# Second expert layer of a transformer block: results turned back to rows in the next expert's leaf

**Profiler page.** How to read it: one execution, slowest core, us unless ns; L and a number is a source line. 1 busy time by engine, 2 the same in 40 slices (tenths; PEclk the granted TensorE clock), 3 DMA queues, 4 the chain that set the end, 5 groups by cost and what they waited for, 6 DMA issues and landing times. The chain is left out here.

```text
span 2135.7 us, 22374 instructions
## 1 busy us (share of the span) xinstructions
PE 1689.2 (79%) x7560; PEld 1178.2 (55%) x7561; DVE 725.3 (34%) x1568; ACT 490.7 (23%) x1077; POOL 242.6 (11%) x277
## 2 busy tenths in 40 slices
PE   0786778877959997599994999899629777878682
PEld 0684656653325443577671444455428676778682
DVE  7915999928560033100003544234320000000002
ACT  1323444310002101122221343345212211122110
POOL 0002444402020000100001000122030000000003
PEclk9756888768979999699996999689759888989896
DMA  6003132110040100699934000000434534345403
GB/s 212 3 13 115 61 103 93 41 48 0 0 177 0 79 0 7 215 353 311 310 129 154 15 15 8 28 0 0 161 113 156 191 118 149 132 176 190 176 17 108
DMA packets 87685, 223.14 MB, mean 104 GB/s; under 512 B 11267, under 2 KB 24979, under 8 KB 77812
## 3 DMA queue, kind: packets, MB, share of 16 engines
q1 hardware_dynamic: 80366, 202.69, 27.2%
q0 software_dynamic: 7168, 18.45, 2.8%
HBM read 197.35 MB, written 23.76 MB: 104 GB/s over the span
## 5 line engine op out<-in xcount | busy, mean ns | idle before, releaser
L1693 PE MATMUL pair_ph<-g_XT,slot_W 128*128 128x240 f32 (+6 forms) x1024 | 202.0, 364 | 97.9 <-issue 97.9
L1693 PEld LDWEIGHTS pair_ph<-g_XT,slot_W 128*128 128x128 f32 x1024 | 188.6, 208 | 110.7 <-issue 99.7
L1704 PE MATMUL pair_py<-g_NY,slot_W 128*128 128x240 f32 (+6 forms) x1024 | 182.2, 340 | 0.5 <-issue 0.5
L1619 DVE TENSOR_SCALAR g_NY<-pair_py,pair_b2e 128x240 f32<-128x240 f32 (+6 forms) x32 | 13.9, 434 | 485.9 <-PE pair_py L1704 485.9
L1704 PEld LDWEIGHTS pair_py<-g_NY,slot_W 128*128 128x128 f32 x1024 | 171.5, 190 | 9.0 <-issue 0.7
L1655 ACT ACTIVATE g_NY<-pair_ph,pair_b1e 128x240 f32<-128x240 f32 (+6 forms) x128 | 55.5, 434 | 357.7 <-PE pair_ph L1693 357.7
L1452 PEld LDWEIGHTS ffn_ph<-g_XT,slot_W 128*128 128x128 f32 x1024 | 117.5, 195 | 4.2 <-issue 4.2
L1452 PE MATMUL ffn_ph<-g_XT,slot_W 128*128 128x125 f32 x1024 | 117.7, 278 | 0.4 <-ACT g_XT L1406 0.4
L1471 PE MATMUL ffn_py<-slot_W,g_XT 128*125 128x512 f32 x256 | 111.8, 594 | 0.6 <-issue 0.5
L1075 PE MATMUL mlp_py<-slot_W,mlp_HT 128*100 128x512 f32 x256 | 111.1, 592 | 0.7 <-ACT mlp_HT L1039 0.7
L1383 DVE TENSOR_TENSOR ffn_Y<-ffn_py,ffn_b2r 125x512 f32<-125x512 f32 x8 | 5.5, 691 | 247.9 <-PE ffn_py L1471 190.7
(11 more groups left out here) (352 smaller groups left out, 2571.3 us busy)
## 6 DMA issues: line engine op xcount, KB each, us to landing
slot_W<-in_e_w_dram SPq DMA_DIRECT2D x32, 4096.0 KB, 23.5
topk_CT<-in_ctxT_dram SPq DMA_DIRECT2D x8, 1083.0 KB, 9.5
slot_W<-in_W_dram SPq DMA_DIRECT2D x2, 4096.0 KB, 21.5
topk_CR<-in_ctx_dram SPq DMA_DIRECT2D x8, 960.0 KB
rows<-kern_zeros SPq DMA_DIRECT2D x6, 1024.0 KB
pair_XE<-rows SPq DMA_DIRECT2D x8, 768.0 KB, 4.5
results<-pair_Y POOLq DMA_DIRECT2D x8, 768.0 KB, 4.0
topk_Wf<-in_Wf_dram SPq DMA_DIRECT2D x8, 512.0 KB, 3.2
```

The lines of the kernel that those rows point to most:

```text
L1693: ins = pe.matmul(ph[:, f % 4, 0:w], W1[:, k, f * 128:(f + 1) * 128], XET[:, k, 0:w], start=k == 0, stop=k == KD - 1)
L1704: ins = pe.matmul(py[:, m % 2, 0:w], W2[:, f, m * 128:(m + 1) * 128], HT[:, f, 0:w], start=f == 0, stop=f == KF - 1)
```

**Timings so far.**

| | before |
|---|---|
| time, median of 3 runs | 2142.98 us (2141.19 to 2144.82) |
| profiled execution, its own time | 2137.45 us |
| its span in the profile | 2135.7 us |
| PE busy | 1689.2 us, 79% of the span |
| DVE busy | 725.3 us, 34% |
| ACT busy | 490.7 us, 23% |
| mean DMA rate | 104 GB/s |

**Reference program.**

```python
B, S, D, F, E, K = (2, 1024, 512, 2048, 8, 2)      # sizes of the weights: D, F, E
...
xe = jnp.zeros((e, C, d), dtype=xt.dtype)
xe = xe.at[idx1, pos1].add(xt * keep1[:, None])
xe = xe.at[idx2, pos2].add(xt * keep2[:, None])
h = jax.nn.gelu(jnp.einsum('ecd,edf->ecf', xe, W1) + b1[:, None, :], approximate=False)
ye = jnp.einsum('ecf,efd->ecd', h, W2) + b2[:, None, :]
out = ye[idx1, pos1] * (w1 * keep1)[:, None] + ye[idx2, pos2] * (w2 * keep2)[:, None]
```

**Patch.** The turn of an expert's results leaves its own leaf and is done in the next expert's leaf, behind the first two blocks of its products with W1; the last expert's is done behind the branch. It takes all four row blocks whatever the width; the third and fourth go to banks of `pt` in place of `ph`. VectorE's copies follow behind its branch and take four blocks too. Each of the two steps gets a counter of its own (`PZ`, `VZ`). The semaphores of the gathers are shared by the two expert layers.

```diff
         ph = c.ps("ph", [128, 4, 512])
         py = c.ps("py", [128, 2, 512])
         s_b, s_x, s_y = (c.sem(n) for n in ("biases_in", "rows_in", "rows_out"))
-        s_g = [c.sem(f"gathered{b}") for b in range(B)]
+        s_g = G.gathered
         s_free, s_out = c.sem("results_free"), c.sem("x_out")
 
         PT = Steps(c.sem("turned"), [f"t{k}" for k in range(KD)])
-        P = Steps(c.sem("products"), [f"h{f}" for f in range(KF)] + [f"y{m}" for m in range(KD)] + ["z"], ahead=1)
+        P = Steps(c.sem("products"), [f"h{f}" for f in range(KF)] + [f"y{m}" for m in range(KD)], ahead=1)
+        PZ = Steps(c.sem("results_turned"), ["z"], ahead=1)
         AT = Steps(c.sem("columns"), [f"t{k}" for k in range(KD)])
         A = Steps(c.sem("scalar"), ["b1"] + [f"h{f}" for f in range(KF)], ahead=1)
-        V = Steps(c.sem("vector"), ["b2"] + [f"y{m}" for m in range(KD)] + ["z"], ahead=1)
+        V = Steps(c.sem("vector"), ["b2"] + [f"y{m}" for m in range(KD)], ahead=1)
+        VZ = Steps(c.sem("result_rows"), ["z"], ahead=1)
         VG = Steps(c.sem("combined"), [f"x{n}_{b}" for b in range(B) for n in range(top)])
         block = c.block()
 
...
 
         def row_bank(n):
 
-            return py[:, n, :] if n < 2 else ph[:, n, :]
+            return py[:, n, :] if n < 2 else pt[:, n - 2, :]
 
         def level_of(eng, e):
             return eng.value_load(G.level[0:1, bass.ds(e, 1)], min_val=0, max_val=len(WIDTHS) - 1)
...
         @block.vector
         def _(dve):
             dve.sem_inc(V.sem, len(V.names))
+            dve.sem_inc(VZ.sem, 1)
             dve.wait_ge(s_b, 32)
+
+            def copy_results(e):
+                dve.wait_ge(s_free, e + 1)
+                dve.wait_ge(*PZ("z", e))
+                for n, r in enumerate(rows_of):
+                    ins = dve.tensor_copy(Y[0:r, n, :], row_bank(n)[0:r, :])
+                ins.then_inc(*VZ.done("z"))
+
             with dve.Fori(0, E) as e:
                 dve.wait_ge(*V(f"y{KD - 1}", e - 1))
                 dve.tensor_copy(b2e[:], b2c[:, bass.ds(e, 1), :].rearrange("p o m -> p (o m)")).then_inc(*V.done("b2"))
...
                         dve.wait_ge(*P(f"y{m}", e))
                         dve.tensor_scalar(YT[:, m, 0:w], py[:, m % 2, 0:w], b2e[:, m:m + 1], None,
                                           ALU.add).then_inc(*V.done(f"y{m}"))
-                    dve.wait_ge(s_free, e + 1)
-                    dve.wait_ge(*P("z", e))
-                    for n, r in blocks(w):
-                        ins = dve.tensor_copy(Y[0:r, n, :], row_bank(n)[0:r, :])
-                    ins.then_inc(*V.done("z"))
 
                 by_level(dve, level_of(dve, e), 0, len(WIDTHS), [(V, V.next)], rows)
+                copy_results(e)
             for b in range(B):
-                dve.wait_ge(s_g[b], 32)
+                dve.wait_ge(s_g[b], 16 + 32)
                 for n in range(top):
                     if n:
                         dve.wait_ge(*VG(f"x{n - 1}_{b}"))
...
                                            G.ident[0:r, 0:r])
                     ins.then_inc(*PT.done(f"t{k}"))
 
+            def turn_results(e):
+
+                pe.wait_ge(*V(f"y{KD - 1}", e - 1))
+                for n, r in enumerate(rows_of):
+                    for m in range(KD):
+                        ins = pe.transpose(row_bank(n)[0:r, m * 128:(m + 1) * 128], YT[:, m, n * 128:n * 128 + r], G.ident[:])
+                ins.then_inc(*PZ.done("z"))
+
             def expert(i, e, slot, last=False):
                 W1, W2 = slot.W1, slot.W2
 
...
                     pe.wait_ge(slot.s_w1, 16 * i + 16)
                     for f in range(KF):
                         if f == 2:
-
-                            pe.wait_ge(*V("z", e - 1))
+                            turn_results(e)
                         if f >= 4:
                             pe.wait_ge(*A(f"h{f - 4}", e))
                         for k in range(KD):
                             ins = pe.matmul(ph[:, f % 4, 0:w], W1[:, k, f * 128:(f + 1) * 128], XET[:, k, 0:w],
                                             start=k == 0, stop=k == KD - 1)
                         ins.then_inc(*P.done(f"h{f}"))
+                    pe.wait_ge(*VZ("z", e - 1))
                     if not last:
                         turn_rows(e + 1)
                     pe.wait_ge(slot.s_w2, 16 * i + 16)
                     pe.wait_ge(*A(f"h{KF - 1}", e))
                     for m in range(KD):
 
-                        pe.wait_ge(*(V(f"y{m - 2}", e) if m >= 2 else V("z", e - 1)))
+                        if m >= 2:
+                            pe.wait_ge(*V(f"y{m - 2}", e))
                         for f in range(KF):
                             ins = pe.matmul(py[:, m % 2, 0:w], W2[:, f, m * 128:(m + 1) * 128], HT[:, f, 0:w],
                                             start=f == 0, stop=f == KF - 1)
                         ins.then_inc(*P.done(f"y{m}"))
-                    pe.wait_ge(*V(f"y{KD - 2}", e))
-                    for n, r in blocks(w):
-                        for m in range(KD):
-                            if n == 0 and m == KD - 1:
-                                pe.wait_ge(*V(f"y{KD - 1}", e))
-                            ins = pe.transpose(row_bank(n)[0:r, m * 128:(m + 1) * 128], YT[:, m, n * 128:n * 128 + r], G.ident[:])
-                    ins.then_inc(*P.done("z"))
-
-                by_level(pe, level_of(pe, e), 0, len(WIDTHS), [(P, P.next), (PT, PT.next)], products)
+
+                by_level(pe, level_of(pe, e), 0, len(WIDTHS), [(P, P.next), (PT, PT.next), (PZ, PZ.next)], products)
 
             turn_rows(0)
             with pe.Fori(0, E // 2 - 1) as i:
...
                     expert(i, 2 * i + u, slot)
             for u, slot in enumerate(slots):
                 expert(E // 2 - 1, E - 2 + u, slot, last=u == 1)
+            turn_results(E)
 
         @block.gpsimd
         def _(pool):
...
             pool.memset(Y[:], 0.0).then_inc(s_free, 1)
             ye_v = ye.rearrange("(e r) d -> e r d", e=E)
             with pool.Fori(0, E) as e:
-                pool.wait_ge(*V("z", e))
+                pool.wait_ge(*VZ("z", e))
                 one = ye_v[bass.ds(e, 1)].rearrange("o r d -> (o r) d")
                 pool.dma_start(one[0:R * whole, :].rearrange("(n r) d -> r n d", n=whole), Y[:, 0:whole, :]).then_inc(s_y, 16)
                 if whole < NT:
...
         G.ident, G.eps = c.sb("ident", [128, 128]), c.sb("eps", [128, 1])
 
         G.here = c.sem("waits_met")
+        G.gathered = [c.sem(f"gathered{b}") for b in range(B)]
         G.mv, G.rs = c.sb("mv", [T, B, 2]), c.sb("rs", [T, 2, B])
         G.slot, G.wt = c.sb("slot", [T, 2, B], I32), c.sb("wt", [T, 2, B])
         G.far, G.level = c.sb("far", [1, 1], I32), c.sb("level", [1, E], I32)
```

More of the change, by code:

```diff
@@ L1530, in stage_pair_experts @@
     NX = 16 if whole == NT else 32
-    blocks = lambda w: [(n, min(128, w - 128 * n)) for n in range((w + 127) // 128)]
     w1, w2, xe, ye = I["e1_w1"], I["e1_w2"], G.xe1, G.ye1
```

**After the run.** The kernel now needs 0.63% less time.

The changed kernel takes 2130.06 us (median of 13 runs, 2123.62 to 2138.75) against 2144.67 us before (13 runs, 2136.31 to 2150.95): a ratio of 0.9937, 95% interval 0.9922 to 0.9952. It is faster by some 13 us at this ratio, 14.6 us by the medians, where about 10 us slower was forecast. The profiled execution has a span of 2125.7 us against 2135.7 us.

The account below looks back on a forecast made before the run. TensorE was taken to bound the kernel, through its products and the issue stretches between experts. Boundaries +7 us net, earlier branching -3.5 us and the end +7 us gave about +10 us: 2153 us, range 2136 to 2165.

Parts of the forecast that it names:

- how much the program gains by running ahead: At expert boundaries, TensorE's branching stays but starts earlier without the wait: estimated 0.5 us each, 3.5 us in all.
- the bias addition and the old turns leave the path: At seven expert boundaries, the addition, turns and hand-overs leave TensorE's path: 9 us, half a microsecond more at the first.
- the turns in the next leaf: In the next expert's leaf, 16 transposes take 2.4 us, adding 17 us; boundaries lose about 7 us net.
- the end: After the last expert: jump 4.3 us, turns 3 us, copies about 2.6 us, against 2.5 us now; grows by 7 us.
- The rival: At boundaries, VectorE's branching and store slow TensorE's code loading; without them each returns 3 us: 2132 us; chance of faster 0.17.

**Why the prediction was wrong.**

The prediction was about 10 us slower, 2153 us; the kernel took 2130.06 us against 2144.67 us, a ratio of 0.9937 (0.9922 to 0.9952).

**The main cause is the wait that no longer stands ahead of the branch.** In the kernel before, the last thing that TensorE did in a leaf (the code of one expert for one width) was to wait for VectorE's last bias addition and to turn the results. Its program could not reach the branch to the next expert before that. After the change nothing at the end of a leaf has to be waited for; the program hands out the last products and goes on to the branch while they run. At four of the seven boundaries between experts, the ones read for it, the first 16 KB packet of code comes 2.6 to 3.4 us before the last product ends; before the change it came within 0.4 us of the end of the last turn. Each of the seven stretches between experts in which TensorE only branches got shorter by 2.5 to 3.3 us, 92.3 to 72.0 us in all. With that wait alone put back into the changed kernel the stretches were 96.2 us and the time 2158.44 us, a ratio of 1.0078 to the kernel before. With 16 products added behind the wait in the kernel before, the stretches fell to 74.1 us, though the copies, the store and VectorE's branching stayed in them.

**The step that failed: how much the program gains by running ahead.** The prediction expected the branching to stay as long as it was and, without the wait, to start a little earlier. It put that at 0.5 us a boundary, 3.5 us in all, with no row behind the figure. The mechanism was right and its size wrong: it measured 2.9 us a boundary, 20.3 us. That one term turns +10 us into about -7 us, which is the wrong sign by itself.

**Right: the bias addition and the old turns leave the path.** The prediction took these off TensorE's path at seven boundaries, 9.5 us. In the trace before, the seven stretches from the last product to the end of the turns hold 9.4 us.

**Close: the turns in the next leaf.** The prediction put 17 us, seven times 2.4 us, by the turn of the incoming rows. The results turn in 1.74 us where the granted clock is 1.00, and in 15.4 us in all. That holds eight turns, since the first expert's leaf turns too, though there is nothing to turn yet; the prediction had overlooked this one.

**Mis-sized: the end.** For the last expert, whose results are turned behind the branch, the prediction put +7 us: 4.3 us for a jump in front of the last turns, 3 us for the turns and 2.6 us for the copies. The time from the last product to the last copy grew by 3.45 us, from 2.54 to 5.99 us. The jump does cost 3.89 us, seen in the kernel with the wait put back, where nothing hides it. In the changed kernel the running ahead hides most of it, and 1.09 us is left after the bias addition. The 16 turns then took 1.98 us; behind the jump that nothing hides they took 3.70 us, more than the 3 us put for them.

**The sum by the two traces:** -20.3 us of issue, -9.4 us of additions and old turns, +15.4 us of new turns, -1.0 us of products, +3.45 us at the end, together -11.9 us. Of the difference of the spans, -10.0 us, the rest is a later start of the first leaf (+2.5 us) and the part behind the last copy (-0.6 us: the last store ends 1.2 us sooner after its copies, the gather takes 0.7 us longer). The issue stretch ahead of the first leaf was 4.8 to 8.0 us in the five kernels profiled, in no order that the change explains, so we don't put the later start down to the change.

**The rival was right in direction and wrong in cause.** The prediction's way to a faster kernel was that VectorE's branching and the store of the results slow TensorE's code loading, and would give back 3 us a boundary when they moved. The boundaries gave back 2.9 us, but for the other reason; that the figure came out was luck. With both moved out of the stretch and TensorE's wait left in place, the kernel took 2142.35 us, a ratio of 0.9993 (0.9979 to 1.0006), and the stretches 90.0 us. VectorE's copies, and its way out of its own leaf, were still in the stretch there. But with the wait alone put back into the changed kernel, copies and store were out of it, and the stretches were 96.2 us. A number that fits does not settle the cause; a saving that is nearly the same at 9 us and at 18 us of branching pointed to one jump hidden in part, not to every jump made faster.

**What to carry to other kernels.**

Where an engine branches at run time, look at the last wait ahead of the branch: work behind that wait hides part of the branching, and a wait for another engine there exposes all of it. Move what needs the wait past the branch, even if it then costs more work; here 15.4 us of turns bought back 20.3 us of issue and 9.4 us of waits and old turns. Issue time ahead of a loop or branch in the chain of waits isn't fixed: see how long before the last product the first code packet comes.

**What the runs showed of the hardware.**

- A jump is dear in this program: 3.89 us from the last bias addition to the first turn, in the kernel with the wait put back, with the way out of the leaf in between, nothing queued, and one 16 KB packet of code in that time. The stretches between experts before come to 4.4 us a jump, by an estimate that counts the jumps in the program (92.33 us / 21). The Trainium skill gives about 51 ns for an unconditional branch and 108 ns for a compare and branch (Advanced Engine Details and Errata, Control Flow Timing). The 3.89 us here hold the whole way with the loading of code, and are, by an estimate from that page's figures, 36 to 76 times as long. The Trainium skill tells of that loading, too: code comes in 16 KiB blocks fetched in sequence, and a taken branch out of the loaded ones waits for a fetch (Runtime: NRT & Kernel Launch, Instruction fetch mechanics). The trace agrees, with three to seven 16 KB packets at each boundary between experts.
- How far TensorE's program runs ahead: the first packet came 3.4 us ahead of the last product at 0.231 us a product (29.53 us / 128), 2.8 us ahead at 0.204 us, so about 14 to 15 recorded products. In the kernel with the wait put back, the packet came about 1 us after the wait had ended; if that is the way from branch to packet, the program was, by estimate, some 19 products ahead, or 38 entries if each product's weight load counts as one. The Trainium skill gives TensorE's queue 64 entries (Advanced Engine Details and Errata, Engine Queue Depths). No run here shows that depth, nor what bounds the running ahead.
- What the clock does after a pause, at the last turns. The two views by stretch (window, us, busy time of PE, PEld, DVE, ACT, POOL, then granted clock, DMA share, GB/s), first of the changed kernel, then of the one with the wait put back:

```profile
2085.06:2087.04 1.98, 1.97 (x16) 1.62 (x16) 0.00 (x0) 0.00 (x0) 0.00 (x0) 1.00 0.04 8
```

```profile
2112.55:2116.25 3.70, 3.68 (x16) 2.96 (x16) 0.00 (x0) 0.00 (x0) 0.00 (x0) 0.50 0.02 4
```

  The same 16 turns took 1.98 us at a granted clock of 1.00 (2.4 GHz) after a pause of 1.50 us, and 3.70 us at 0.50 (1.2 GHz) after one of 4.3 us. In these two executions the shorter pause went with turns that were 1.7 us shorter.
